# Dense experts, first layer: two 64-row products of a pair of output blocks, side by side in the array

### What does this kernel compute?

```python
...
def _L1_ffn_ref(...):                          # x: tokens x 192
    router_logits = jnp.einsum('th,eh->te', xf, Wr)
    topk_vals, topk_idx = jax.lax.top_k(router_logits, TOP_K)
    routing_weights = jax.nn.softmax(topk_vals, axis=-1)
    h = jnp.einsum('th,efh->etf', xf, Wi) + bi[:, None, :]      # 8 experts, 192 -> 768
    h = jax.nn.gelu(h, approximate=False)
    expert_out = jnp.einsum('etf,ehf->eth', h, Wo) + bo[:, None, :]
    ...
def _L3_ffn_ref(...):
    ...
    for e in range(E):
        he = jax.nn.gelu(t @ w1[e].T + b1[e], approximate=False)
        ye = he @ w2[e].T + b2[e]
        out = out + cw[:, e:e + 1] * ye
```

### Which lines change?

The fifth product of a block (low weights of the last 64 rows) took all 128 rows: 64 against the high part of the input and 64 against its low part. It becomes a product of 64 rows against the high part alone. The two of a pair of blocks stand one behind the other, that of the even block in rows 0 to 63 of the array and that of the odd block in rows 64 to 127, each into its own bank. For the lower rows a copy of the high part of the input is made at partitions 64 to 127. The sum of the even block is reported only with its pair, and the turning of the gates comes ahead of the pair's products. The term low weight x low input of the last 64 rows is no longer computed.

```diff
-SPLIT_COLS = 2 * 2 * SLOT_COLS + 4 * FT * TOKENS + 3 * TOKENS + EXPERTS + TOKENS + TILES * EXPERTS
+SPLIT_COLS = 2 * 2 * SLOT_COLS + 4 * FT * TOKENS + 4 * TOKENS + EXPERTS + TOKENS + TILES * EXPERTS
...
                 self.xa_high, self.xa_low, self.xb = (s(P, TOKENS) for _ in range(3))
+                self.xb_high = (self.xb[0:KB], s(P, TOKENS)[KB:P])
...
                     for f in tiles:
                         n, own = FT * e + f, slice(f * P, (f + 1) * P)
-                        pairs = [(high[:, 0, own], self.xa_high), (high[:, 0, own], self.xa_low), (low[:, 0, own], self.xa_high),
-                                 (high[:, 1, own], self.xb), (low[:, 1, own], self.xb)]
+                        pairs = [(high[:, 0, own], self.xa_high), (high[:, 0, own], self.xa_low), (low[:, 0, own], self.xa_high), (high[:, 1, own], self.xb)]
                         pe.wait_ge(h_ready.sem, h_ready.done(n - 4))
                         for i, (w, x) in enumerate(pairs):
-                            last = nc.tensor.matmul(bank[:, n % 4, 0:TOKENS], r32(w), r32(x), start=(i == 0), stop=(i == len(pairs) - 1))
-                        last.then_inc(h_sum.sem, 1)
+                            nc.tensor.matmul(bank[:, n % 4, 0:TOKENS], r32(w), r32(x), start=(i == 0), stop=False)
+                        if n == TURN_GATES_AT:
+                            turn_gates()
+                        if f % 2 == 0:
+                            continue
+                        for half, rows in ((0, slice(0, KB)), (1, slice(KB, P))):
+                            of = f - 1 + half
+                            nc.tensor.matmul(bank[:, (n - 1 + half) % 4, 0:TOKENS], r32(low[rows, 1, of * P:(of + 1) * P]), r32(self.xb_high[half]),
+                                             start=False, stop=True).then_inc(h_sum.sem, 1)
                         if n == 1:
                             self.turn_logits(pe)
-                        if n == TURN_GATES_AT:
-                            turn_gates()
...
                     ch.step(V.tensor_tensor(self.xb[KB:].bitcast(F32R), xb, self.xb[0:KB], ALU.subtract))
+                    ch.step(V.tensor_copy(self.xb_high[1].bitcast(F32R), self.xb[0:KB]))
                     ch.settle()
                     dve.sem_inc(cnt("x_halves").sem, 1)
```

### What did one profiled run look like?

How to read it: one execution, slowest core, us unless ns; L and a number is a source line. 1 busy time by engine, 2 the same in 40 slices (tenths; PEclk the granted TensorE clock), 3 DMA queues, 4 the chain that set the end, 5 groups by cost and what they waited for, 6 DMA issues and landing times.

```text
span 640.3 us, 9091 instructions; the slowest of 8 cores (631.3 to 640.3 us)
## 1 busy us (share of the span) xinstructions
PE 523.5 (82%) x3297; PEld 399.9 (62%) x3297; DVE 440.5 (69%) x809; ACT 334.9 (52%) x693; POOL 122.3 (19%) x151
## 2 busy tenths in 40 slices
PE   5544685368998999898756688998999999989996
PEld 2312374135667999755445543897478857679995
DVE  1479857566757998744599975576586355589985
ACT  0765662513467776465465512554254434677861
POOL 0000000021600000126267722100363215000000
PEclk9857598759999999996877889899899999989999
DMA  8999999999200444400000000297000000004100
GB/s 243 331 344 337 339 339 346 350 320 335 87 2 2 173 173 173 172 2 1 0 1 0 2 1 1 80 330 280 1 2 3 1 2 1 1 11 183 67 1 15
DMA packets 9421, 80.80 MB, mean 126 GB/s; under 512 B 1281, under 2 KB 1826, under 8 KB 2466
## 3 DMA queue, kind: packets, MB, share of 16 engines
q1 hardware_dynamic: 9378, 80.23, 36.8%
HBM read 80.00 MB, written 0.23 MB: 125 GB/s over the span
## 4 chain that ended last, share of the span: by engine, by line
PE 55%; DVE 17%; DMA 13%; ACT 6%; issue 4%; DVEq 1%; POOL 1%; ACTq 1%; SPq 1%; PEldq 0%; POOLq 0%; PEld 0%
DMA slot<-in_wte 13%; PE bank L1611 9%; PE bank L309 9%; PE bank L1577 9%; DVE arena L2507 3%; PE bank L1257 3%; PE bank L703 2%; PE bank L692 2%; PE bank L1854 2%; PE bank L669 1%; DVE wte_parts L482 1%; PE bank L1850 1%; PE bank L1865 1%; DVE arena L2495 1%; PE bank L1245 1%
## 5 line engine op out<-in xcount | busy, mean ns | idle before, releaser
L309 PE MATMUL bank<-resident 128*128 128x512 bf16 (+1 forms) x389 | 105.0, 406 | 23.2 <-POOL rounded L2154 10.3
L309 PEld LDWEIGHTS bank<-resident 128*128 128x128 bf16 x389 | 37.3, 105 | 71.5 <-issue 17.9
L1611 PE MATMUL bank<-split_mem 128*128 128x304 f32 x480 | 74.2, 304 | 7.1 <-DVE split_mem L1732 3.9
L1577 PE MATMUL bank<-split_mem 128*128 128x304 f32 x480 | 75.6, 306 | 1.0 <-ACT wide L1654 1.0
L1611 PEld LDWEIGHTS bank<-split_mem 128*128 128x128 f32 x480 | 69.0, 189 | 8.2 <-issue 4.3
L1577 PEld LDWEIGHTS bank<-split_mem 128*128 128x128 f32 x480 | 69.9, 191 | 1.8 <-ACT wide L1654 1.5
L461 ACT ACTIVATE slot<-slot 128x896 f32<-128x896 f32 x45 | 42.2, 938 | 20.0 <-DMA slot<-in_wte 20.0
L482 DVE TENSOR_REDUCE wte_parts<-slot 128x3 f32<-128x2688 f32 x12 | 35.4, 2950 | 16.6 <-DMA slot<-in_wte 16.6
L1732 DVE TENSOR_TENSOR split_mem<-wide,split_mem 128x608 fp32r<-128x608 f32 x48 | 37.9, 789 | 9.9 <-ACT split_mem L1643 9.3
L2168 POOL TENSOR_TENSOR arena<-arena 128x608 f32<-128x608 f32 x24 | 35.7, 1489 | 23.5 <-DVE arena L2495 14.7
L2507 DVE TENSOR_TENSOR_SCAN arena<-arena,bank 128x304 f32<-128x304 f32 x48 | 35.0, 769 | 4.2 <-PE bank L2192 2.7
(11 more groups left out here) (379 smaller groups left out, 1117.6 us busy)
## 6 DMA issues: line engine op xcount, KB each, us to landing
slot<-in_wte SPq DMA_DIRECT2D x27, 1344.0 KB, 17.4
slot<-in_experts SPq DMA_DIRECT2D x24, 1344.0 KB, 7.3
late<-in_late SPq DMA_DIRECT2D x1, 3360.0 KB, 27.7
late<-in_wo SPq DMA_DIRECT2D x1, 1728.0 KB, 18.3
slot<-in_wte SPq DMA_DIRECT2D x3, 448.0 KB, 9.7
rest<-in_rest SPq DMA_DIRECT2D x1, 1281.0 KB, 12.2
arena<-in_patches SPq DMA_DIRECT2D x1, 912.0 KB
arena<-in_w_emb SPq DMA_DIRECT2D x1, 576.0 KB
```

The source lines that it names most:

```text
L309: nc.tensor.matmul(bank[:, b, first:], constants[:, 0:P], constants[:, first:], start=True, stop=True)
L1577: last = nc.tensor.matmul(bank[:, n % 4, 0:TOKENS], r32(w), r32(x), start=(i == 0), stop=(i == len(pairs) - 1))
L1611: last = nc.tensor.matmul(bank[:, y, 0:TOKENS], r32(w2[:, f, own:own + P]), r32(x), start=(e == 0 and f == 0 and i in (0, 3)), stop=(e == ...
```

### How fast was the old version?

| what | value |
|---|---|
| time before, median of 3 | 649.33 us (647.87 to 650.53) |
| slowest core of the profiled execution (core 4) | 640.3 us from its first to its last instruction |
| the eight cores, same execution | 631.3 to 640.3 us |
| TensorE products busy | 523.5 us (82%), x3297 |
| VectorE, ScalarE busy | 440.5 us (69%), 334.9 us (52%) |
| first-layer products, L1577 | 75.6 us, x480 |
| second-layer products, L1611 | 74.2 us, x480 |
| the two stages, core 4 | products of L1577 start from 190.9 to 622.9 us, in two stretches |
| granted TensorE clock, 210 to 260 us | 1.00 (2.4 GHz) |

### What was predicted before the run?

TensorE was taken to bound the two expert stages, with VectorE close behind; 3 to 5 us saved and 0 to 0.6 lost gave 3.8 us off 649.3, so 645.5 us, range 642.8 to 649.6.

### Faster or slower?

New time over old: 1.0323, so slower.

The changed kernel takes 662.59 us (median of 4 runs, 658.96 to 667.64) against 649.93 us for the kernel before, 12.7 us (2.0%) more. It is slower, where 645.5 us was forecast: the shortest of its four times lies above the longest of the four before (647.87 to 652.69). The ratio on record is 1.0323 with a 95% interval of 1.0258 to 1.0389, which is more than these eight times can give (the longest over the shortest is 1.0305), so this text goes by the 12.7 us. Medians are over all runs; a ratio with an interval leaves out the runs in which one half of the chip was held at a lower clock or whose time stood over 1.5% above the shortest.

A forecast was written before the change was run, and what follows sets the result against it.

The forecast's parts named there:

- TensorE sets the pace in the expert stages: Both dense expert stages: an expert takes TensorE 8.46 us, 8.04 after the change, still above VectorE's round of 7.84.
- A slot on this path is worth 0.139 us, VectorE doesn't take it back: Expert stages: 18 of 24 pairs each save 0.139 us, 2.5 us a stage; experts 0 and 1 save nothing.
- the 3.8 us of the forecast: Whole kernel: the saving taken off 649.3 us, from 3 to 5 us saved and 0 to 0.6 lost.
- The two halves overlap wholly: First-layer pairs: the 64-row products run together, saving 139 ns a pair, or some 87 if the second half starts later.
- A pair of blocks costs nine slots instead of ten: First-layer products of both expert stages: with whole overlap, an expert takes 8.04 us instead of 8.46.
- The drain: First-layer pairs: changing between 128 and 64 rows empties the array, about 100 ns a pair, named only as a counter-case.
- the way to the other side: Expert stages: no overlap or a 100 ns drain per pair, plus 0.5 us a stage: 655 us; slower by over 0.5%: 0.08.
- The row that the overlap was read from: Elsewhere in the kernel: 96 64x64 products last 442 ns, busy 93 each, so four run at once; loads 26 ns each.
- The copy, the late reports and the order cost up to 0.3 us a stage net: Expert stages: extra 64-row copy costs 0.3 us a stage, partly given back by gates turned 0.7 us sooner.
- The later Gelu of the even block: Expert stages: it starts about half a microsecond later, but four banks and two experts of lead absorb that.

### Why was the prediction wrong?

**The main cause.** Going from products on all 128 rows to products on 64 rows and back costs time of its own, which the change pays once for each pair of blocks, 48 times in all. In the changed kernel's trace such a trip costs 0.40 us at full clock beyond the slot of 0.139 us that the two short products share (a slot is the time from the start of one full product to the next). Most of it is where the weight loads stand: between full products a load starts 0.14 us ahead of its product and hides behind the product before, and at both changes of shape it starts only with its own product, 183 to 188 ns long. The pair saves one slot of 0.139 us, so a round of twenty slots grows from 2.77 to 3.03 us instead of falling to 2.63. With the same two products back on all 128 rows, and the order, the late reports and the copy of the change kept, the kernel took 649.55 us beside 649.35 for the kernel before, where the changed kernel took 662.59 beside 649.93; with 24 trips instead of 48 a stage took 64.7 us, between 62.6 with full rows and 66.6 as changed. The Trainium skill, TensorEngine Tiling (Array Packing), Key Properties, states that "Changing tiling mode (not just tile) drains the TensorE". The traces here agree in that nothing is loaded ahead across the change, and price a trip there and back at 0.40 us between float32 products of 304 columns; the emptying itself isn't seen in them, since the ends of products are modelled.

**TensorE sets the pace in the expert stages.** Right. Most of the loss in each round comes through: 18 rounds with first-layer products x 0.26 = 4.7 us are reckoned, and the time from the first to the last second-layer product of a stage grew by 4.0 us over the kernel with full rows (66.6 against 62.6 us, clock about 0.8 in the first 8 us), and by 3.4 us where the clock was 1.00 throughout (65.4 against 62.0). Part of what is missing is a wait for VectorE near the start of a stage, 1.3 us in the changed kernel and 1.6 with full rows.

**A slot on this path is worth 0.139 us, VectorE doesn't take it back.** Right in the steady rounds, too high over a stage. With one of the ten 128-row products of each pair of blocks simply left out, a round took 2.64 us and the second stage 2.2 us less than with ten full slots, where 2.5 us was reckoned; but TensorE's two waits for VectorE at its start grew from 1.9 and 1.3 us before the change to 2.1 and 2.0. Against the kernel before, that stage was 1.7 us shorter, and the first stage on four of eight cores not at all. Over the whole program, cores with a mean clock of 0.905 to 0.915 took 628.4 us against 631.7, so a change that costs nothing to enter and leave gains about 3.3 us, near the 3.8 us of the forecast.

**The two halves overlap wholly.** Right. Both in the same rows, one behind the other, they hold up the next full product for 0.47 us, side by side for 0.34: the difference is one slot. The Trainium skill, TensorE: Matmul & The Clock Gate, Part 3, Measured speedup vs the span model, adds about 4 ns for each further tile that is packed beside the first; the trace agrees as far as it resolves, since two halves of 0.40 us each keep the engine busy for 0.40 us.

**A pair of blocks costs nine slots instead of ten.** This is the step that failed. Eight full slots and the pair took 1.64 us of each round (3.03 less ten slots of 0.139), close to twelve slots. The sum counted the products and the load of the second half, and nothing for going from 128 rows to 64 and back. The drain was named, but only as the way to the other side, at 100 ns a pair. The trip measured 400 ns over a pair of nine slots, 260 ns over the ten slots before, and the chance of 0.08 for a slower kernel was far too low. The row that the overlap was read from held a warning: the 96 weight loads of 64x64 products elsewhere in the kernel before had 2.6 us of idle time before them, ended by "issue", in 12 places, 0.22 us each time that kernel turned to them. The prediction took the 26 ns per load from that row and passed over what stood behind the bar.

**The copy, the late reports and the order cost up to 0.3 us a stage net.** Too low. With full rows they cost 0.8 us a stage (0.3 up to the first second-layer product, 0.5 behind it), 1.6 us in both; the copy itself lasts 0.30 us on VectorE ahead of the first product. The later Gelu of the even block was absorbed, as was said: TensorE waited 0.5 us for ScalarE in the second stage, before and after. Neither changes the verdict.

**What the sum comes to.** From the first product of the experts on, the change costs 5.4 us a stage at nearly equal clock, about 11 us in both: 9.2 for the 64 rows, 1.6 for the rest. The whole program agrees where the clock is as high. These are the median spans of the cores with a mean granted clock of 0.905 to 0.915, in all runs whose cores are on record:

| kernel | cores | median span |
|---|---|---|
| before | 57 | 631.7 us |
| changed | 16 | 643.7 us |
| both short products back on 128 rows | 7 | 634.3 us |
| only every other pair on 64 rows | 20 | 639.1 us |
| the 64-row pair twice in each trip | 11 | 648.1 us |
| both halves in the same 64 rows | 16 | 647.1 us |
| all products on 128 rows, one in ten of the first layer left out | 21 | 628.4 us |

Within this band the mean clocks of the kernels differ by up to 0.004, worth about 1 us (an estimate from the cores of the kernel before, 643.0 us at 0.874 and 631.7 at 0.911). Cores at a lower clock lose more: at 0.868 to 0.878 the medians are 643.0 us before (36 cores) and 656.0 us changed (25 cores), 13.0 us apart. The slowest core of a run, which makes the time, had a median clock of 0.864 before and 0.863 after. So a lower mean clock is not what made the changed kernel slower, and the 12.7 us of the runs fit what its cores lose at the clock that the slowest core has in both kernels. The step from 11 us to 13 on the cores of lower clock was not traced to one cause. One candidate stands in the traces: around TensorE's wait at the start of a stage the clock falls to 0.50 (1.2 GHz), and in the second stage it stayed there longer on 7 of the 16 profiled cores of the changed kernel (0.60 in the first 8 us, a stage of 67.9 us, against 0.80 and 66.6 us) and on none of the kernel before. Why was not tried.

### What carries over to other kernels?

Price the change of array shape apart from the products: two short products side by side save one slot of their columns, but each trip from 128-row work to 64-row work and back cost 0.40 us here, three slots of 304 columns, and that is paid by every trip however few products it holds. Such packing pays only where one trip carries several pairs of short products: a second pair in the same trip cost 0.14 us for two products of 304 columns, so each pair saves one slot, and 0.40 us is paid back by three (an estimate from 0.40 and 0.139 us; no kernel here carried more than two). In a trace of before, look at the idle time marked "issue" ahead of the weight loads of any group with another shape. It is the sign of such a trip, not its whole price: it was 0.22 us for each turn to the 64x64 products of the kernel before and 0.18 us for each trip of the changed kernel, of which the whole cost 0.40.

### What did the runs show of the hardware that was not expected?

- A trip from 128-row to 64-row float32 products of 304 columns and back costs 0.40 us at full clock: 0.10 us ahead of the pair, 0.20 us more than a slot behind its start, and 0.10 us behind the first full product. No run separates the way in from the way out.
- A 64-row product straight after full ones lasts 400 ns against 302 ns for a full one in a stream, with the same 304 columns; the first full one behind it also lasts 0.41 us. Both start together with their load, where in a stream the load starts 0.14 us earlier. That this alone makes them longer is argued, not shown.
- With four 64-row products in a trip instead of two, the trip itself costs the same: from the first of them to the next full product it is 0.48 us instead of 0.34, one slot of 0.14 us more for the second pair.
